# A two-layer hybrid model on one core: another order of ScalarE's work inside the state-space scan, and one maximum moved to VectorE

## The edit

ScalarE: in `time_steps_1` the four instructions that read bank 5 become two Identity copies with the bias, into the m_dt tile; `m_dt_clip` is signalled behind the second; Abs is then taken of both halves at once from SBUF (128x512), and Exp follows. In each group the decays of n+1 now stand ahead of `ff_silu` and of `time_steps_2`, and `time_steps_2` moves from group 8c+4 to group 8c+5. VectorE: its `time_steps_2` moves from group 8c+5 to 8c+6, and its last addition takes the maximum with 0 as well, since m_dt now holds v and not max(v, 0).

```diff
                     for r in range(2):
-                        bias = col("b_dt", i % DT + r, i % DT + r + 1)
-                        go(A(m_e[:, r], ps[:, 5, r * HL:(r + 1) * HL], ACT.Abs, bias=bias))
-                        go(A(m_dt[:, i % 4 + r], ps[:, 5, r * HL:(r + 1) * HL], ACT.Relu, bias=bias), s["m_dt_clip"] if r else None)
+                        go(A(m_dt[:, i % 4 + r], ps[:, 5, r * HL:(r + 1) * HL], ACT.Identity, bias=col("b_dt", i % DT + r, i % DT + r + 1)),
+                           s["m_dt_clip"] if r else None)
+                    own(s["m_dt_clip"], 0)
                     own(s["act_step"], 0)
+                    did(A(m_e, m_dt[:, i % 4:i % 4 + 2], ACT.Abs))
                     go(A(m_e, m_e, ACT.Exp, scale=-1.0), s["m_dt_exp"])
...
                 last_kept(n - 2)
+                decays(n + 1)
                 if local % FF_GROUPS == 4 and local // FF_GROUPS + 1 < FK:
                     ff_silu(local // FF_GROUPS + 1)
-                if g == 0 and i % 2 and (half, i) != (1, DT - 1):
+                if g == 1 and i % 2 and (half, i) != (1, DT - 1):
                     time_steps_2()
-                decays(n + 1)
...
-                    did(V.tensor_tensor(dt, dt, m_v, ALU.add), s["m_dt"])
+                    did(V.scalar_tensor_tensor(dt, dt, 0.0, m_v, ALU.max, ALU.add), s["m_dt"])
...
-                    elif g == 1:
+                    elif g == 2:
                         time_steps_2(i + 1)
```

## The program it belongs to

```
xc   = silu(conv(proj x))                  # 1024 channels
ts, Bm, Cm = rms(xc @ W_x.T) in 3 parts    # 32, 16, 16 columns
dt   = softplus(ts @ W_dt.T + b_dt)        # the time steps, 1024 channels
A    = -exp(A_log)                         # 1024 x 16
state[t] = state[t-1] * exp(dt[t] * A) + (dt[t] * xc[t]) * Bm[t]   # 16 states a channel
y[t] = sum over states of state[t] * Cm[t];  y += xc * D
```

## The kernel as it stood

| | |
|---|---|
| median of 3 runs | 2874.97 us (2860.74 to 2878.42) |
| the profiled execution, its own time | 2877.72 us |
| its span, first to last instruction | 2875.9 us |
| busy: PE, DVE, ACT, POOL | 86%, 69%, 53%, 33% |
| mean granted TensorE clock | 0.921 |
| the two scans | 627 to 952 us and 1096 to 1423 us, 23% of the span |

### Profiler output for the unedited kernel

The page is one execution under the profiler, slowest core; times in us unless marked ns, Lnnn a source line. Parts: engine busy times, 40 slices in busy tenths (PEclk is TensorE's granted clock), DMA queues, the critical chain, the costliest instruction groups (busy, mean ns, idle before and its releaser), DMA issues.

```text
span 2875.9 us, 38543 instructions
## 1 busy us (share of the span) xinstructions
PE 2474.5 (86%) x13208; PEld 1932.7 (67%) x13208; DVE 1977.7 (69%) x3089; ACT 1521.7 (53%) x3265; POOL 947.1 (33%) x862
## 2 busy tenths in 40 slices
PE   6886888859888866989799799998899999998778
PEld 4334337648778655878777578886678887776556
DVE  3742753458889655979853577876578876479995
ACT  1551561157786226787520266665176665488941
POOL 3022025500002510001367547674546675432110
PEclk9787789969999977999999899999999999999878
DMA  6215126421121112122023101121201121211000
GB/s 214 49 49 155 34 71 198 142 88 52 52 88 41 52 50 72 52 74 74 23 67 110 58 27 56 47 64 45 59 27 53 47 57 54 59 45 30 12 1 30
DMA packets 104121, 185.48 MB, mean 64 GB/s; under 512 B 10648, under 2 KB 19480, under 8 KB 103800
## 3 DMA queue, kind: packets, MB, share of 16 engines
q1 hardware_dynamic: 103928, 183.01, 21.1%
HBM read 151.58 MB, written 31.00 MB: 63 GB/s over the span
## 4 chain that ended last, share of the span: by engine, by line
PE 54%; DVE 21%; ACT 9%; issue 5%; POOL 1%; DVEq 0%; ACTq 0%; POOLq 0%
PE ps L717 47%; PE ps L731 6%; DVE m L1758 2%; ACT m L1348 1%; DVE f_lo L1548 1%; PE ps L859 1%; DVE k_low L1947 1%; DVE m_front L1679 1%; DVE tables L1947 1%; DVE k_rows L1954 1%; DVE m L1732 1%; ACT m L1327 1%; DVE stat L1563 1%; ACT tables L1317 1%; DVE f_hi L1547 1%
## 5 line engine op out<-in xcount | busy, mean ns | idle before, releaser
L655 POOL TENSOR_SCALAR w_hi<-w_in 128x512 fp32r<-128x512 f32 x346 | 250.9, 725 | 1404.1 <-DMA w_in<-units 690.8
L656 POOL TENSOR_TENSOR w_lo<-w_in,w_hi 128x512 fp32r<-128x512 f32 x346 | 477.3, 1379 | 28.9
L717 PE MATMUL ps<-hT_hi,w_lo 128*128 128x512 f32 x864 | 366.3, 424 | 30.7 <-DVE a L1593 14.2
L717 PE MATMUL ps<-hT_lo,w_hi 128*128 128x512 f32 x864 | 347.8, 403 | 0.0
L717 PE MATMUL ps<-hT_hi,w_hi 128*128 128x512 f32 x864 | 347.6, 402 | 0.0
L1758 DVE TENSOR_TENSOR_SCAN m<-m,m 128x1028 f32<-128x1028 f32 x128 | 304.8, 2381 | 11.2 <-ACT m L1348 3.8
L717 PEld LDWEIGHTS ps<-m,tables 128*128 128x128 f32 x2048 | 255.3, 197 | 44.0 <-ACT tables L1317 17.0
L717 PE MATMUL ps<-m,tables 128*128 128x128 f32 x2048 | 259.2, 281 | 25.2 <-ACT tables L1317 25.2
L1317 ACT ACTIVATE tables<-ps 128x512 f32<-128x512 f32 x256 | 139.5, 594 | 148.0 <-PE ps L731 147.7
L1348 ACT ACTIVATE m<-m_rows,negA 128x256 f32<-128x256 f32 x512 | 217.5, 503 | 0.2
L717 PEld LDWEIGHTS ps<-hT_hi,w_lo 128*128 128x128 f32 x864 | 169.8, 197 | 67.1 <-DVE a L1593 17.6
(11 more groups left out here) (265 smaller groups left out, 5337.8 us busy)
## 6 DMA issues: line engine op xcount, KB each, us to landing
w_in<-units SPq DMA_DIRECT2D x357, 256.0 KB, 2.6
w_hi<-halves_scratch SPq DMA_DIRECT2D x62, 256.0 KB, 3.5
w_lo<-halves_scratch SPq DMA_DIRECT2D x62, 256.0 KB, 4.2
stack_scratch<-a SPq DMA_DIRECT2D x48, 256.0 KB
a<-stack_scratch SPq DMA_DIRECT2D x64, 192.0 KB, 4.4
m<-bc_scratch SPq DMA_DIRECT2D x16, 512.0 KB, 5.7
halves_scratch<-w_hi SPq DMA_DIRECT2D x31, 256.0 KB, 3.2
halves_scratch<-w_lo SPq DMA_DIRECT2D x31, 256.0 KB, 3.4
```

The source lines that it names most:

```text
L655: c["did"](nc.gpsimd.tensor_scalar(w_hi[:, r], w, 1.0, 1.0, ALU.mult, ALU.mult), s["unit_hi"])
L656: c["did"](nc.gpsimd.tensor_tensor(w_lo[:, r], w, w_hi[:, r].bitcast(F32), ALU.subtract), s["unit_split"])
L717: ins = T.matmul(out, lhsT, rhs, start=start, stop=stop)
```

## Forecast, written ahead of the run

VectorE and TensorE bound the two scans, each waiting for the other. Of 44.7 us of skip waits 31.1 go, plus 2.9 from bank 5, minus 4.8 for clock and 0.5 for ScalarE: 28.7 gained, 2848 us, range 2830 to 2868.

## On the chip

Run time went down by 1.1%.

The changed kernel takes 2836.2 us (median, 2832.36 to 2841.23) against 2869.9 for the kernel before in the same runs: ratio 0.9888, 95% interval 0.9864 to 0.9912, a gain of 33.7 us or 1.1%. A repeat of it in a later series gave 0.9887 (0.9844 to 0.9930). The forecast was 2848, with 2830 to 2868 as its range.

The account below looks back on a forecast made before the run.

Parts of the forecast that it names:

- my own case: Whole kernel: the walked gain holds, from 2837 to 2861 us; chance 0.62, including bank 5 bringing nothing.
- rival 1: Skip waits of groups 5 and 29 fall away nearly whole and the clock stays up: 2836 us; chance 0.12.
- The pot: VectorE's waits in the skip for TensorE's outputs, both scans: 44.7 us the change can draw from.
- clock term: TensorE at low clock after longer idles at groups 6 and 30, both scans: 4.8 us lost, bounds 0 and 9.6.
- Step 1: Bank 5 copied out early: TensorE's wait falls from 1.07 to 0.35 us; 2.9 us on the path.
- rival 5: Bank 5 is held by ScalarE coming late, so early copies give nothing: 2852 us; counted within the 0.62.
- Step 2: ScalarE's order, decays first and logarithm one group later: TensorE's 0.84 stall and VectorE's 1.67 skip wait go in pair three.
- the margins of 0.4 and 0.2: Time to spare, in us, for ScalarE's copies of groups 20 and 21 before TensorE's outputs want them.
- Step 3: ff_silu behind the decays: fits bank 4 by 0.7 us; only groups 22 and 46 wait about 1.1, absorbed.
- Step 4: VectorE's maximum fused into the last addition of the time steps: no gain, within 0.1 us of zero in all.
- Rival 3: ScalarE's block is longer in its new place, the copy of group 21 2.5 us later: 2883 us; chance 0.03.
- Rivals 2 and 4: 2: copies of groups 20 and 21 late, 2866 us, chance 0.18; 4: ff_silu delays bank 4, 2916, chance 0.05.

Follow-up runs that it names:

- e8: The changed kernel with 16 transposes of the identity filling TensorE's idle ahead of the turns of groups 6 and 30; ratio 0.9839 to the kernel before.
- e10: Both order moves without the early bank 5 copy, against the kernel before, with TensorE's bank 5 wait filled by 8 transposes; ratio 0.9920, scans 609.33 us.
- e5: The kernel before with each pair's logarithm taken four times, lengthening ScalarE's block in its old place; ratio 1.0179 to the kernel before.
- e6: The changed kernel with each pair's logarithm taken four times, lengthening ScalarE's block in its new place; ratio 0.9911 to the kernel before.
- e7: The changed kernel with ff_silu again ahead of the decays, the logarithm still behind both; ratio 0.9844 to the kernel before, scans 602.18 us.
- e3: The kernel before with only the logarithm one group later, decays still behind it; ratio 0.9919 to the kernel before, scans 615.24 us.

## Afterwards

### Why the prediction was right, and where its sizes were off

The direction, the path and the size class hold: forecast 2848, measured 2836, 0.4% apart and inside the range; its gain was 27 to 29 us, the measured one 33.7. But 2836.2 lies just below my own case (2837 to 2861), at the edge of rival 1, and not by rival 1's mechanism: 17.7 us of skip waits stayed, and the clock did fall. The part that I had walked came out; a part that I had hardly entered made the rest.

*The pot* (skip waits of 44.7): shown. 27.0 of it went. The sum had 31.1 less the clock term of 4.8, so 26.3.

*The clock term* was near its size. The skips of group 9 wait 1.29 and 1.30 and that of group 33 in the first scan 1.32, where the walk had left nothing: 3.9 of the forecast 4.8 (e8 fills the idles ahead of groups 6 and 30, and neither wait is there). In the fourth place, group 30 of the second scan, the clock stayed up behind an idle of 2.46. One reading under the term was wrong: the outputs of 3.64 followed an idle of 2.06, not of 2.15, just as those of 2.05 did. So the length of the idle alone did not decide, before or after. I had not foreseen group 54: its turns wait 4.66 for VectorE in both scans (2.06 and 2.07 before) and take 1.94, and the skip of group 57 in the first scan waits 0.86.

*The term that was too small* is what VectorE wins outside the skips: 4 x 0.72 = 2.9, less 0.5 for ScalarE. I had taken the skips for the whole pot. Measured, the other waits fell by 8.9. Those of the product in group 11 went from 1.33 and 2.88 to 0.73 and 0.74; of the 2.88 some 1.5 was low clock in the kernel before (four turns of group 9 took 1.11, and that pair took 37.91 against 36.37 in the first scan), a loss for which the sum had nothing. Those of the product in group 35, together with those of the inputs ahead of it, went from 13.9 to 9.8, and those of the inputs of groups 4 and 5 from 8.8 to 6.7; how much of these is order, bank 5 or clock stays open. 6.5 us too little here and 0.7 in the skips make the difference between 28.7 and some 36, the 35.6 of the scans.

*Step 1, bank 5*: the wait fell from 1.07 to 0.34 (walked: 0.35) in five groups of each scan, not in all seven: in group 33 from 3.43 to 2.70, in group 1 from 2.19 to 0.34 and to 1.47. So rival 5 is out. The direct worth is 4.4 us by e10 (walked: 2.9, in pairs 2 and 5 alone; e10 has it in pairs 2, 3, 4 and 6, as its skips of groups 21 and 45 wait 0.44). ScalarE's own steps: Abs of 128x512 takes 0.63, near the row chosen.

*Step 2, the order*: right, and the margins of 0.4 and 0.2 held: in no pair a wait for L1318 in groups 8c+4 and 8c+5. New waits of 0.7 stand ahead of the outputs of group 2 in the first scan and of group 34 in the second, where ScalarE writes diagonals. e5 and e6 show the mechanism from both sides.

*Step 3*: bank 4 waits 1.01 in groups 21 and 45 (walked: 1.1), hidden, by e7.

*Step 4*: the fused maximum takes 0.69, but 1.64 once in each scan (last section).

*Skips that stay*: group 5 waits 4.50 and 4.98 (walked 4.8), group 29 waits 1.73 and 1.74 (walked 2.0).

*Rival 3*: the drain that the Trainium skill, "ScalarE: Activation LUTs", section "What ACT_TABLE_LOAD costs", gives behind a table load is not in these rows. In its new place the second load still is followed at once, 1177.52 + 1.28 and the decays at 1178.81. Rivals 2 and 4 did not come true; e3 shows rival 2's stall, where decays stand behind the block, and that it was absorbed where the clock stayed up.

The profiled spans differ by 45.3: 35.6 in the scans, 11.9 ahead of the first, where both kernels are the same, and minus 2.2 between and behind them. Why the stretch ahead of the first scan differs by so much from profile to profile is open.

### What to carry to other kernels

On an engine that serves two others in order, ask of each long block what stands right behind it, and who waits for that: here 2.0 us more cost 2.9 a pair ahead of the copies and 0.36 one group later. Walk one period by the rows of the timeline before moving it, and find who has slack there; the walk got most of the waits that it named to within 0.3 us. Then list every wait of the engine that bounds, not only the largest: a quarter of the gain, 8.9 us, was in waits that the sum hardly held. A stall on TensorE is worth more than its length when the clock falls behind it, before the change as well as after: price both sides.

### What the hardware did that I had not expected

The clock fell behind short idles: after a wait of only 1.07 four turns took 0.74 to 1.12 in 16 of 50 cases and 0.66 in the others, and after 2.10 the clock of the next 4 us was 0.68 in the first scan of the change, while the first scan of its repeat kept it behind the same idle. Sixteen transposes without use in the idle kept it up in all four places of e8, eight in the ten places of e10 where they filled the wait of 1.07. They did not in group 33 of e10, where an idle of 2.55 was left behind them: four turns took 1.07 in the first scan and 0.65 in the second.

Instructions of VectorE took longer where GpSimd was at work. Where GpSimd splits weights late in the first scan of the changed kernel

```profile
880.95 1.57 POOL L656 TENSOR_TENSOR w_lo<-w_in,w_hi 128x512 fp32r<-128x512 f32 x1
882.62 0.94 POOL L655 TENSOR_SCALAR w_hi<-w_in 128x512 fp32r<-128x512 f32 x1
```

the fused maximum took 1.64 instead of 0.69 and the addition ahead of it 0.98, the two instructions having been moved to where GpSimd runs; it is so in both scans:

```profile
880.43 0.98 DVE L1709 TENSOR_TENSOR tables<-m_rows,tables 128x512 f32<-128x512 f32 x1
881.44 1.64 DVE L1710 SCALAR_TENSOR_TENSOR m_rows<-m_rows,tables 128x512 f32<-128x512 f32 x1
```

That they overlap is shown; that GpSimd is the cause I did not test. The Trainium skill, "SBUF — State Buffer", section "SBUF: two separate sides", says that a VectorE instruction with two SBUF inputs and a GpSimd instruction that reads SBUF share a port pair, which the one that starts first holds for its whole length while the other blocks. The rows don't decide it. The maximum is 0.95 longer than elsewhere, and the two GpSimd instructions overlap it by 1.08 and 0.46; the addition is 0.29 longer, and the GpSimd instruction ahead of those shown (from 879.81, of 1.06) overlaps it by 0.44. The overlaps are of the size of the lengthening and match it in neither case.
